# One more table by one-hot matmul instead of by gather, and the dense layers ahead of the second gram, in a DLRM tower

## The diff under test

The eleventh table of 1000 rows is looked up by one-hot matmuls too: a sixth unit, with one table and so 16 matmuls, in place of two gathers and two transposes a half. The 16 tables left make four units of four a tile (there were five, the last with one table). The ring of one-hot parts has 4 slots instead of 5, so two parts instead of three are made ahead behind the first gram. Ids are loaded once more per half, between the 8th and the 9th of the 29 reads of pairs. In the second tile's rows the order on TensorE and ScalarE becomes: layer 1 steps 0 and 1, unit 2, layer 1 steps 2 and 3, layer 2, unit 3, layer 3, and then the gram.

```diff
@@ -4,7 +4,7 @@
 
 BATCH, FEATURES, D = 2048, 27, 128
 SMALL_VOCAB = 1000
-ONEHOT_TABLES = 10
+ONEHOT_TABLES = 11
 HALF, TILE = 256, 128
 HALVES = BATCH // HALF
 FIRST, LAST = 0, HALVES - 1
@@ -71,13 +71,13 @@
     VS = 2
     parts = [(n, v0) for n in range(len(units)) for v0 in range(0, VB, VS)]
     ID_SLOTS = 3
-    HOT_SLOTS = 5
-    assert len(units) == 5 and len(parts) % HOT_SLOTS == 0 and TQ == 5 and VP <= 128
+    HOT_SLOTS = 4
+    assert len(units) == 6 and len(parts) % HOT_SLOTS == 0 and TQ == 4 and VP <= 128
 
 
 
     plan = ([("hot", 0), ("hot", 1), ("tile", 0, 0), ("hot", 2), ("tile", 0, 1), ("hot", 3), ("tile", 0, 2), ("hot", 4),
-             ("tile", 0, 3), ("tile", 0, 4)] + [("tile", 1, u) for u in range(TQ)])
+             ("tile", 0, 3), ("hot", 5)] + [("tile", 1, u) for u in range(TQ)])
     BUILDS = len(plan)
     BUILD_BANKS, GRAM_BANKS = 2, 4
 
@@ -119,6 +119,7 @@
     M1, M2 = H1 // 128, H2 // 128
 
     reads = pair_reads()
+    SOME_READS = 8
     CHUNK_READS = [len([r for r in reads if r[1] == c]) for c in range(3)]
 
 
@@ -234,8 +235,6 @@
         TILE_OUT = 16 * GROUP
 
 
-        LAYER1_STEPS = [(0, (2,)), (1, (3,)), (2, (4,)), (3, ())]
-
         def gram_piece(t, b):
 
             src = gram_banks[b][0:GM, 0:GB * DUO * PG].rearrange("p (g c) -> p c g", g=GB)
@@ -331,13 +330,15 @@
                 next_ids(i, 0, at, 3)
                 write_gram(i - 1, 1)
                 next_ids(i, 1, at, 4)
-                read_pairs(i - 1, range(len(reads)))
+                read_pairs(i - 1, range(SOME_READS))
+                next_ids(i, 2, at, 5)
+                read_pairs(i - 1, range(SOME_READS, len(reads)))
                 if more:
-                    next_ids(i, 2, at + HALF, 2)
+                    next_ids(i, 3, at + HALF, 0)
                 next_bottom(i, at)
                 if more:
-                    next_ids(i, 3, at + HALF, 0)
                     next_ids(i, 4, at + HALF, 1)
+                    next_ids(i, 5, at + HALF, 2)
                     write_gram(i, 0)
                 store(i - 1, at - HALF)
 
@@ -359,10 +360,12 @@
                     next_ids(0, 0, 0, 3)
                 if q == 8:
                     next_ids(0, 1, 0, 4)
+                if q == 9:
+                    next_ids(0, 2, 0, 5)
             load_bottom(0)
-            next_ids(0, 2, HALF, 2)
             next_ids(0, 3, HALF, 0)
             next_ids(0, 4, HALF, 1)
+            next_ids(0, 5, HALF, 2)
             write_gram(0, 0)
             half(1, HALF)
             with sp.Fori(2, LAST) as i:
@@ -480,7 +483,7 @@
             def grams(i, more=True):
                 for t in range(2):
                     empty_gram(i, t)
-                    for a in ((0, 1, 2), (3, 4))[t] if more else ():
+                    for a in ((0, 1), (2, 3))[t] if more else ():
                         make_hot(i + 1, a)
 
             dve.wait_ge(consts_made, 1)
@@ -613,24 +616,24 @@
                 empty_gram(i, 0)
 
             def second_rows(i, dense=None):
-                for m, lookups in LAYER1_STEPS:
-                    if dense is not None:
-                        layer1(dense, m)
-                    for u in lookups:
-                        emb_tile(i, 1, u)
-
-            def second_tile(i, dense=None):
-                empty_gram(i, 1)
                 if dense is not None:
-                    for m in range(M2):
-                        layer2(dense, m)
+                    layer1(dense, 0)
+                    layer1(dense, 1)
+                emb_tile(i, 1, 2)
+                if dense is not None:
+                    layer1(dense, 2)
+                    layer1(dense, 3)
+                    layer2(dense, 0)
+                    layer2(dense, 1)
+                emb_tile(i, 1, 3)
+                if dense is not None:
                     layer3(dense)
 
             def half(i, dense):
                 features(i, dense)
                 first_tile(i, dense)
                 second_rows(i, dense)
-                second_tile(i, dense)
+                empty_gram(i, 1)
 
             for q in range(4):
                 split_table(q)
@@ -648,14 +651,15 @@
             load_weights()
             emb_hot(FIRST, 3)
             emb_tile(FIRST, 0, 2)
+            split_table(10)
             emb_hot(FIRST, 4)
             emb_tile(FIRST, 0, 3)
-            emb_tile(FIRST, 0, 4)
+            emb_hot(FIRST, 5)
             for u in range(EARLY):
                 emb_tile(FIRST, 1, u)
             first_tile(FIRST)
             second_rows(FIRST)
-            second_tile(FIRST)
+            empty_gram(FIRST, 1)
             half(1, 0)
             with act.Fori(2, LAST) as i:
                 half(i, i - 1)
@@ -737,7 +741,7 @@
                 last.then_inc(built, 1)
 
             def pair_products(i, t):
-                pe.wait_ge(emb_done, BUILDS * i + nth("tile", t, TQ - 1) + 1)
+                pe.wait_ge(emb_done, BUILDS * i + (BUILDS if t else BUILDS - TQ))
                 for b in range(4):
                     if t == 1 and b % 2 == 0:
                         pe.wait_ge(gram_dve, GRAMS * i + b // 2 + 1)
@@ -754,7 +758,7 @@
                     last.then_inc(grammed[b % 2], 1)
 
             def end_products(t):
-                pe.wait_ge(emb_done, BUILDS * LAST + nth("tile", t, TQ - 1) + 1)
+                pe.wait_ge(emb_done, BUILDS * LAST + (BUILDS if t else BUILDS - TQ))
                 for b in range(2):
                     for g in range(EB):
                         for k in range(GROUP):
@@ -843,28 +847,32 @@
                     pair_products(i, 0)
 
             def second_rows(i, dense=None):
-                for m, lookups in LAYER1_STEPS:
-                    if dense is not None:
+                if dense is not None:
+                    for m in (0, 1):
                         layer1_bottom(dense, m)
                         layer1_pairs(dense, m)
-                    for u in lookups:
-                        transpose_tile(i, 1, u)
-
-            def second_tile(i, dense=None):
+                transpose_tile(i, 1, 2)
+                if dense is not None:
+                    for m in (2, 3):
+                        layer1_bottom(dense, m)
+                        layer1_pairs(dense, m)
+                    for m in range(M2):
+                        layer2(dense, m)
+                transpose_tile(i, 1, 3)
+                if dense is not None:
+                    layer3(dense)
+
+            def second_tile(i):
                 if is_half(i, LAST):
                     end_products(1)
                 else:
                     pair_products(i, 1)
-                if dense is not None:
-                    for m in range(M2):
-                        layer2(dense, m)
-                    layer3(dense)
 
             def half(i, dense):
                 features(i)
                 first_tile(i)
                 second_rows(i, dense)
-                second_tile(i, dense)
+                second_tile(i)
 
             pe.wait_ge(consts_made, 3)
             features(FIRST)
```

## The computation

```python
e = jnp.stack([tbl_0[ids[:, 0]], ..., tbl_26[ids[:, 26]]], axis=1)   # (2048, 27, 128)
interactions = jnp.einsum('bfd,bgd->bfg', e, e).reshape(B, 27 * 27)
x = interactions[:, TRIL_IDX]                                        # pairs i > j, 351 of them
z = jnp.concatenate([r_bottom_mlp_out, x], axis=1)
h = jnp.concatenate([z, r_bottom_mlp_out], axis=1)                   # (2048, 607)
h = jnp.maximum(h @ W_top1 + b_top1, 0.0)                            # 512
h = jnp.maximum(h @ W_top2 + b_top2, 0.0)                            # 256
y = h @ W_top3                                                       # 1
```

## Baseline

| what | value |
|---|---|
| time, median of 3 runs | 401.52 us (400.66 to 406.29) |
| the profiled execution's own time / span | 402.02 us / 400.2 us |
| TensorE (PE) busy | 340.2 us, 85% |
| GpSimd (POOL) busy | 277.4 us, 69% |
| VectorE (DVE) busy | 182.0 us, 45% |
| ScalarE (ACT) busy | 139.3 us, 35% |
| TensorE's granted clock, mean | 0.961 |
| chain that ended last | PE 53%, POOL 23%, DMA 12%, issue 10% |

### Its profile

The page is one execution under the profiler, slowest core; times in us unless marked ns, Lnnn a source line. Parts: engine busy times, 40 slices in busy tenths (PEclk is TensorE's granted clock), DMA queues, the critical chain, the costliest instruction groups (busy, mean ns, idle before and its releaser), DMA issues.

```text
span 400.2 us, 11263 instructions
## 1 busy us (share of the span) xinstructions
PE 340.2 (85%) x4438; PEld 318.7 (80%) x4438; DVE 182.0 (45%) x450; ACT 139.3 (35%) x263; POOL 277.4 (69%) x279
## 2 busy tenths in 40 slices
PE   0376889935999959999999969999799989998787
PEld 0375779924989959899989959899689978997666
DVE  2578547901338342392439223472339333741030
ACT  2235252422423422225422522235323533235233
POOL 6788777777777777777777777777777777771000
PEclk9989999975999987999999988999999999999999
DMA  7999964575325472366725471444436461641000
GB/s 113 238 235 241 239 167 114 98 94 110 88 55 143 88 162 61 92 116 100 146 68 131 102 150 47 118 91 101 143 58 139 95 160 53 136 84 40 3 3 1
DMA packets 49795, 44.28 MB, mean 111 GB/s; under 512 B 30309, under 2 KB 42093, under 8 KB 49767
## 3 DMA queue, kind: packets, MB, share of 16 engines
q1 hardware_dynamic: 39440, 24.26, 31.5%
q0 software_dynamic: 8704, 17.84, 17.0%
q10 hardware_dynamic: 1623, 1.79, 1.6%
HBM read 39.01 MB, written 4.85 MB: 110 GB/s over the span
## 4 chain that ended last, share of the span: by engine, by line
PE 53%; POOL 23%; DMA 12%; issue 10%; ACT 1%; DVE 0%; POOLq 0%; ACTq 0%
PE ps_build L724 23%; POOL rows L390 23%; DMA rows<-tbl_dram,idx 12%; PE ps_dense L770 7%; PE ps_gram L750 7%; PE ps_dense L798 5%; PE ps_dense L806 2%; PE ps_build L736 2%; PE ps_gram L736 2%; PE ps_gram L770 1%; PE ps_gram L762 1%; PE ps_build L798 1%; ACT embT L545 1%; DMA idx<-ids_dram 0%; PE ps_gram L817 0%
## 5 line engine op out<-in xcount | busy, mean ns | idle before, releaser
L390 POOL DMA_INDIRECT rows<-tbl_dram,idx x272 | 276.6, 1017 | 84.6 <-issue 80.2
L724 PE MATMUL ps_build<-hot,table 125*128 125x256 f32 x1280 | 164.9, 289 | 24.6 <-DVE table L405 18.8
L724 PEld LDWEIGHTS ps_build<-hot,table 125*128 125x128 f32 x1280 | 158.7, 196 | 28.3 <-issue 21.5
L430 DVE TENSOR_SCALAR hot<-id_raw 125x512 fp32r<-125x512 f32 x320 | 121.3, 441 | 32.2 <-PE ps_build L724 30.6
L538 ACT COPY embT<-ps_build 128x512 f32<-128x512 f32 x40 | 32.3, 807 | 109.4 <-PE ps_build L724 100.5
L750 PEld LDWEIGHTS ps_gram<-embT 128*53 128x53 f32 x1792 | 46.9, 133 | 4.2 <-ACT embT L545 3.1
L750 PE MATMUL ps_gram<-embT 128*53 128x52 f32 x1792 | 48.7, 217 | 1.4 <-ACT embT L545 0.9
L736 PE MATMUL ps_build<-ident,rows 128*128 128x128 f32 x136 | 23.4, 294 | 25.7 <-DMA rows<-tbl_dram,idx 25.3
L736 PEld LDWEIGHTS ps_build<-ident,rows 128*128 128x128 f32 x136 | 16.3, 148 | 28.5 <-issue 14.4
L443 DVE COPY gram<-ps_gram 117x416 f32<-117x416 f32 x28 | 16.1, 589 | 47.1 <-PE ps_gram L750 39.1
L770 PE MATMUL ps_dense<-pairT,w1p 120*128 120x256 f32 (+1 forms) x252 | 37.2, 296 | 0.0
(11 more groups left out here) (57 smaller groups left out, 151.0 us busy)
## 6 DMA issues: line engine op xcount, KB each, us to landing
id_raw<-ids_onehot_dram SPq DMA_DIRECT2D x40, 256.0 KB, 6.4
gram_dram<-gram SPq DMA_DIRECT2D x56, 84.5 KB
raw<-tbl_dram SPq DMA_DIRECT2D x10, 448.0 KB
rows<-tbl_dram,idx POOLq DMA_INDIRECT x272
bot<-bottom_dram SPq DMA_DIRECT2D x8, 128.0 KB
w1p_raw<-w_pairs_dram ACTq DMA_DIRECT2D x1, 720.0 KB
raw<-tbl_dram SPq DMA_DIRECT2D x10, 52.0 KB
w2s<-w_dram ACTq DMA_DIRECT2D x1, 512.0 KB
```

The lines of the kernel that those rows point to most:

```text
L390: nc.gpsimd.indirect_dma_start(rows[:, t, s * D:(s + 1) * D], None, tables[f], bass.IndirectOffsetOnAxis(idx[:, 2 * i + t, f:f + 1], 0)).t ...
L430: last = nc.vector.tensor_scalar(hot[0:VP, a % HOT_SLOTS, v, 0:w, :], shifted, float(v0 + v), None, ALU.is_equal)
L724: last = nc.tensor.matmul(bank[:, q * HALF:(q + 1) * HALF], table[0:VP, units[n][q], bits, row:row + D], hot[0:VP, a % HOT_SLOTS, v, q, :] ...
```

## Measured

The kernel now needs 1.1% more time.

The changed kernel took 409.73 us (median of 15 executions, 402.91 to 415.39), the kernel before 401.52 us (median of 15, 399.3 to 406.29). The ratio of these medians is 1.020; some executions of either kernel fall into a slower state, 8 of the 15 of the changed kernel, and over the fast ones alone the ratio is 1.011, with a 95% interval of 1.0069 to 1.0151. It is slower, by about 1%. The profile shown here is of a later execution of the same kernel, which took 407.73 us, with a span of 405.9 us.

A forecast was written before the change was run, and what follows sets the result against it. GpSimd's gathers were taken to bound the steady kernel, TensorE close behind and deciding after the change. Half 1 from 62 us, half 7 from near 320.5, plus 63.5 gave span 384 and 385.5 us, range 380 to 393.

The forecast's parts named there:

- the sum: Whole kernel: half 0 to 62 us, half 7 beginning near 320.5, last stretch 63.5; span 384, time 385.5 us.
- Steady halves: Halves 2 to 6: GpSimd needs 42.5 us, TensorE 42.6; TensorE decides, some 42.9 us each.
- the 18.7 us that halves 1 to 6 were to save: Halves 1 to 6: 44 us, then some 42.9 each, so half 7 begins near 320.5 instead of 338.4.
- the failed term of the sum: Half 0: two gathers fewer against the eleventh table's work, so half 1 begins at 62 us instead of 61.
- the eleventh table (3.5 us): Half 0: the eleventh table's load, split and matmuls cost about 3.5 us.
- the two gathers (2.7 us back): Half 0: two gathers fewer give 2.7 us back.
- The 7.5 us: Kernel before, half 0: it ended about 7.5 us after the last gather the chain shows there.
- the other failed term: Half 2: some 42.9 us, as for each of halves 2 to 6, with TensorE deciding.
- Half 1 and the end: Half 1 takes 44 us; the last stretch, TensorE's own work, takes 63.5 us with the extra unit instead of 61.8.
- The way to no gain that was named: Every half: with four hot slots one-hot units wait for VectorE 2 us or more; about 399 us; within 2% 0.11, slower 0.03.
- The order of the layers: End of each half: layer 2 goes ahead of the last gather's landing, leaving about 5.5 instead of 10 us behind it.

## Looking back

### Why the prediction was wrong

The forecast was 385.5 us, a gain of 16; the kernel came out slower, at 409.73 us. The main cause is that TensorE and VectorE, not the gathers, set the time of the changed kernel, and that two costs on that path, both absent from the sum, ate the gain. The first is half 0, 10.0 us longer, most of it because the ring that holds the one-hot parts was cut from five slots to four: with VectorE splitting a unit's tables before it makes the unit's last part, instead of behind it, half 0 fell from 71.2 to 63.0 us. The second is a wait of 6.5 us in half 2 for TensorE's own program, behind which its granted clock was lower too. With every gather after half 0 removed the kernel still took 406.52 us, against 408.68.

- **Steady halves: right.** The step "GpSimd needs 42.5 us, TensorE 42.6, so some 42.9 each" was measured to the tenth: 42.9 us for each of halves 3 to 6, and 42.9 again without gathers, so that TensorE does decide there.
- **Where the gain was to come from.** Of the 18.7 us that halves 1 to 6 were to save (277.2 us before, 258.5 forecast), half 1 was to give 10.8, half 2 4.7 and halves 3 to 6 only 3.2 together. Halves 3 to 6 gave 3.1 and half 1 gave 8.6; half 2 lost 4.1. So the steady work was a small part of the gain, and it hung on two halves that run only once.
- **Half 0: the failed term of the sum, 62 us forecast, 71.2 measured.** It priced the eleventh table (3.5 us) and the two gathers (2.7 us back), and these two hold nearly: with the ring's cost repaired half 0 took 63.0 us. It did not price the ring, which cost 8.2 us by these two profiles. (The 7.5 us that it names from the last gather to the end of half 0 are 5.1 by its own row, 56.1 to 61.2; the sum doesn't use them.) With four slots a unit's last part can't be made before the unit before it is through, and the 2.35 us of splits stand behind it; units follow after 8.7 us instead of 6.4, partly because TensorE's granted clock is lower (two of the later units take 5.3 and 5.6 us where the same units took 4.1 before; slower matmuls are 3.9 of the 8.2 us). The ring alone, put into the kernel before, made half 0 5.2 us longer.
- **Half 2: the other failed term, 42.9 us forecast, 51.7 measured.** TensorE stops after its 1335th or 1336th matmul in all five profiled executions with eleven tables and TensorE's loop as it was, with no semaphore and no data missing, and 15 matmuls later when half 2 is written out on TensorE. Each time it goes on 1.4 to 1.7 us after a packet of 16 KiB has landed on the instruction queue (152.45 and 154.05 us in the changed kernel). The four slots alone, put into the kernel before, leave 0.18 us of it after the 1332nd. In the kernel before the packet had landed by 148.3 us, while TensorE waited for a gather until 149.8 us, and it reached the place some 4.5 us after that, so nothing shows. The Trainium skill, "Runtime: NRT & Kernel Launch", section "Instruction fetch mechanics", says that an engine's program comes in blocks of 16 KiB while it runs and that the cost of crossing a block is "mostly hidden". The block size agrees with the trace (19 packets, 0.31 MB in all). "Hidden" holds for half 2 of the kernel before and not for half 2 of this one. Nor does it hold for the last half of either: TensorE stops there twice in the middle of a gram, for 1.40 and 2.43 us before and 2.34 and 1.95 us after, and goes on 1.3 to 1.4 us after such a packet.
- **Half 1 and the end: 2.2 and 1.6 us too low, and half 1 so near by luck.** Half 1 took 46.2 us instead of 44, with a 1.4 us wait behind the splitting of the weights and one of 1.5 us like that of half 2; the end took 65.1 instead of 63.5. But the forecast put half 1 behind a half 0 of 62 us. With half 0 at 63.0 us half 1 took 50.6, for TensorE then waited 4.89 us for a gather: a long half 0 lets the gathers get ahead (56 ran in it at 71.2 us, 48 at 63.0), and the 44 us left that wait out.
- **The way to no gain that was named: the right part, the wrong place.** It had four slots cost 2 us or more in every half. In the changed kernel TensorE waits 0.4 to 0.6 us a half for the one-hot parts of the second unit. The cost lay in half 0, where VectorE has the table splits to do as well.
- **The order of the layers: right in kind.** Moving layers 2 and 3 ahead of the second gram gains in the steady halves, 42.9 against 43.4 us each; the whole time without it was 412.22 us, on another chip. It isn't the landing that it helps, as the forecast had it: in halves 3 to 6 TensorE waits for no gather in either order.

The terms add up: 9.2 us in half 0, 2.2 in half 1, 8.9 in halves 2 to 6 and 1.6 at the end make 21.9, the distance from the forecast span of 384 to the profiled one of 405.9.

Three things stay open. No run took the program's wait away, so its price in the whole time is not measured; in the profile it is the 6.5 us, and slower matmuls behind it. Why the packet lands so late there isn't shown. And repairing half 0 gave 6.4 us in the profiled execution but 1.8 in the medians, a difference that the five executions leave open; in the profiled one half 1 took back 4.4 of the 8.2 us.

### What to carry to other kernels

Before a ring of buffers is made shorter, look for the stage in which the engine that fills it has other work behind the filling: there one slot decides whether that work runs beside the consumer or behind it. When a change takes away a wait, list what that wait was covering (here a program load), and price the gain by the halves that didn't wait, not by the mean. When one stage is made shorter, the next may find its data not there: when half 0 was shortened by 8.2 us, half 1 grew by 4.4. A quick test is to remove the suspected bottleneck altogether: the changed kernel took 406.52 us without a gather after half 0, so no saving on those gathers could have brought it to 385.5. What stood in the way was elsewhere.

### What the runs showed of the hardware

- TensorE stopped for 4.2 to 6.5 us, without a semaphore, at one place of its program (15 matmuls later with half 2 written out), in six profiled executions, and went on 1.4 to 1.7 us after a packet of 16 KiB on the instruction queue had ended. In later passes of the loop it never did so, and in the changed kernel no such packet is on the queue between 168.7 and 348.3 us.
- Smaller stops of the same kind, 1.5 to 1.8 us, came 487 matmuls earlier, after the 848th, in three profiled executions (the changed kernel's two and the one with the old order of layers). In the last half both kernels have stops of 1.4 to 2.4 us.
- After such a stop the granted clock was lower for some us: nine matmuls took 2.12 us instead of 1.24, and half 2 had a mean clock of 0.93 against 1.00 in the halves after it. The kernel before shows the same behind a wait of 4.58 us for a gather (2.12 us for nine, 0.93 in half 2). In half 2 without gathers the stop was 4.15 us, and the half was 7.2 us longer than a steady one.
- With the DMA share down from 0.53 to 0.36, in the run without gathers, the steady halves were no faster: 171.5 against 171.7 us for four.
